# Gated cross-attention and mixture-of-experts kernel: ones matmuls at the start, bias rows split on GpSimd, first key block quantised in halves, x normalised earlier

### Which function is being tuned?

```
h = layernorm(x)                                   # x: 1024 x 256
q = h @ Wq + bq                                    # 16 heads of 16
k, v = split(ctx @ Wkv + bkv)                      # ctx: 6404 x 256
q, k, v = fake_quant_int8(q, k, v)                 # k: one scale for each row and head
attn = fake_quant_uint8(softmax(q @ k.T / 4))
x = x + tanh(g_xattn) * ((attn @ v) @ Wp + bp)
x = x + tanh(g_ffn) * moe(layernorm(x))            # 64 experts, top 8, and a shared one
```

### What was edited?

- TensorE runs 40 matmuls of ones with ones at the start, and 30 more after the first weights' low part, before block 0; they write a PSUM bank that isn't in use yet.
- The key bias is loaded to 65 partitions by ScalarE's queue, which also loads the identity and, after the first weights' copy, x. GpSimd makes the three bias rows, at partitions 0, 32 and 64, in five operations; VectorE's five are gone.
- Block 0 takes its key tiles in the order 0, 1, 2, 3, each with its bias; VectorE quantises tiles 0 and 1 after their half is done, then tiles 2 and 3.
- VectorE normalises x and finishes h right after block 0's low parts; the square root's table is loaded by ScalarE ahead of the first weights, and its square root comes ahead of block 1's high part.
- The memsets of `kT` are spread: one buffer on VectorE at the start, one on GpSimd after block 0's split, one after block 2's.

```diff
--- before.py
+++ after.py
@@ -32,6 +32,7 @@
 NEAR = 3
 STORES = 2
 PARTS = 3
+BKROWS = 32 * (PARTS - 1) + 1
 QR = PARTS * HD
 VT = 4 * NC
 TAILM = LASTW // 4
@@ -61,7 +62,7 @@
 LN255 = 5.541263545158426
 LN_EPS = 1e-5
 QMIN = 1e-8
-VAR1, VAR2 = 7, 6
+VAR1, VAR2 = 3, 6
 
 
 def last_axis(ap, n):
@@ -201,8 +202,8 @@
             kept[n] for n in ("wp", "wps", "bp", "gates", "tgates", "router", "qT", "q0"))
         turned, h, hT, wq, bq, qf, qint, qturn, qscale, qinv = (
             pre[n] for n in ("turned", "h", "hT", "wq", "bq", "qf", "qint", "qturn", "qscale", "qinv"))
-        early = turned[0:PARTS, 1].rearrange("p a b n -> p (a b n)").bitcast(F32)
-        bk, bkr, bkl = (early[:, n * D:(n + 1) * D] for n in range(3))
+        early = turned[0:BKROWS, 1].rearrange("p a b n -> p (a b n)").bitcast(F32)
+        bk, bkr = (early[:, n * D:(n + 1) * D] for n in range(2))
         ctx_hi, ctx_lo, kq, kr1 = (pre[n] for n in ("ctx_hi", "ctx_lo", "kq", "kr1"))
         klo = [pre["klo0"], pre["klo1"]]
         vint, vwords, wkv, wkv_hi, wkv_lo, kint, amax, kscale, kinv, kscale_first = (
@@ -235,7 +236,7 @@
             sem(n) for n in ("x_in", "wk_in", "wv_in", "bk_in", "bv_in", "q_in", "ffn_in"))
         ctx_in = [sem(f"ctx_in{n}") for n in range(NC)]
         first_in, hi_first, lo_first = sem("first_in"), sem("hi_first"), sem("lo_first")
-        made = sem("made")
+        made, made_dve, ident_in, bsteps, k_half = (sem(n) for n in ("made", "made_dve", "ident_in", "bsteps", "k_half"))
         identb_ready, bk3_ready = sem("identb_ready"), sem("bk3_ready")
         w_hi, w_lo = sem("w_hi"), sem("w_lo")
         hi_ready = sem("hi_ready")
@@ -359,6 +360,7 @@
             def near(c):
                 if c == 0:
                     sp.wait_ge(made, 6)
+                    sp.wait_ge(made_dve, 1)
                 sp.wait_ge(turned_taken, c + 1)
                 w = width(c)
                 for u in range(0 if c < NC - 1 else 1, NEAR):
@@ -378,13 +380,10 @@
             sp.dma_start(wkv[:, :, 0:D], io["Wkv"][0]).then_inc(wk_in, 16)
             first = io["ctx"][0:D * KC].rearrange("(p k n) -> p k n", p=P, k=KD)
             sp.dma_start(raw(0, slice(0, D)), first[:, :, 0:D]).then_inc(first_in, 16)
-            sp.dma_start(bk, io["bkv"][:, 0:D].broadcast_to([PARTS, D])).then_inc(bk_in, 16)
             sp.dma_start(raw(0, slice(D, KC)), first[:, :, D:KC]).then_inc(ctx_in[0], 16)
-            sp.dma_start(ident[:, :], io["eye"]).then_inc(bk_in, 16)
             load(1)
             sp.dma_start(wkv[:, :, D:2 * D], io["Wkv"][1]).then_inc(wv_in, 16)
             sp.dma_start(bv[:, :], io["bv"]).then_inc(bv_in, 16)
-            sp.dma_start(x[:, :], io["x"]).then_inc(x_in, 16)
             load(2)
             sp.dma_start(wq[:, :, :], io["Wq"].rearrange("(k p) n -> p k n", p=P)).then_inc(q_in, 16)
             sp.dma_start(bq[:, :], io["bq"].broadcast_to([P, D])).then_inc(q_in, 16)
@@ -429,8 +428,18 @@
         def _(pool):
             pool.memset(ones[:, :], 1.0).then_inc(made, 1)
             pool.memset(bk3[:, :].bitcast(U32), 0).then_inc(made, 1)
+            pool.wait_ge(bk_in, 16)
+            pool.wait_ge(made, 2)
+            hi, mid = (t.bitcast(BF16)[:, 1::2] for t in (bk, bkr))
+            lower, low = slice(32, BKROWS), slice(64, BKROWS)
+            pool.tensor_scalar(bk3[0:1, :], hi[0:1, :], 1.0, 0.0, ALU.mult, ALU.add).then_inc(bk3_ready, 1)
+            for at in (slice(32, 64), low):
+                pool.tensor_tensor(bkr[at, :], bk[at, :], hi[at, :], ALU.subtract).then_inc(bsteps, 1)
+            pool.wait_ge(bsteps, 2)
+            pool.tensor_scalar(bk3[32:33, :], mid[32:33, :], 1.0, 0.0, ALU.mult, ALU.add).then_inc(bk3_ready, 1)
+            pool.tensor_tensor(bk3[low, :], bkr[low, :], mid[low, :], ALU.subtract).then_inc(bk3_ready, 1)
+            pool.wait_ge(bk3_ready, PARTS)
             pool.memset(qT[:, :, :].rearrange("p a n -> p (a n)").bitcast(U32), 0).then_inc(made, 1)
-            pool.memset(kT[:, 0:2, :].rearrange("p a n -> p (a n)").bitcast(U32), 0).then_inc(made, 1)
             pool.memset(q0[:, :].bitcast(U32), 0).then_inc(made, 1)
 
             def split_low(c):
@@ -453,9 +462,10 @@
                                    ALU.subtract).then_inc(parts_ready, 1)
 
             split_low(0)
-            pool.memset(kT[:, 2, :].bitcast(U32), 0).then_inc(made, 1)
+            pool.memset(kT[:, 0, :].bitcast(U32), 0).then_inc(made, 1)
             split_low(1)
             split_low(2)
+            pool.memset(kT[:, 1, :].bitcast(U32), 0).then_inc(made, 1)
             for c in range(NC):
                 if c == 0:
                     pool.wait_ge(k_first, 1)
@@ -566,19 +576,24 @@
                 nc.scalar.copy(turned[:, c % 2].bitcast(U32)[:, :, :, 0:w],
                                pt[:, :, :, :].bitcast(U32)[:, :, :, 0:w]).then_inc(turned_taken, 1)
 
+            act.dma_start(bk, io["bkv"][:, 0:D].broadcast_to([BKROWS, D])).then_inc(bk_in, 16)
+            act.dma_start(ident[:, :], io["eye"]).then_inc(ident_in, 16)
+            act.wait_ge(made, 1)
+            nc.scalar.activation(ln2[:, 1:2], ones[:, 0:1], ACT.Sqrt)
             act.wait_ge(wk_in, 16)
             nc.scalar.copy(wkv_hi[:, :, 0:D], wkv[:, :, 0:D]).then_inc(w_hi, 1)
+            act.dma_start(x[:, :], io["x"]).then_inc(x_in, 16)
             act.wait_ge(first_in, 16)
             nc.scalar.copy(ctx_hi[:, 0, :, 0:D], raw(0, slice(0, D))).then_inc(hi_first, 1)
             split_high(0)
+            act.wait_ge(qsteps, VAR1)
+            nc.scalar.activation(ln[:, 1:2], ln[:, 0:1], ACT.Sqrt).then_inc(root, 1)
             split_high(1)
             act.wait_ge(wv_in, 16)
             nc.scalar.copy(wkv_hi[:, :, D:2 * D], wkv[:, :, D:2 * D]).then_inc(w_hi, 1)
             split_high(2)
             act.wait_ge(k_taken, 1)
             nc.scalar.copy(kq[:, 0], kint[:, :, :]).then_inc(k_first, 1)
-            act.wait_ge(qsteps, VAR1)
-            nc.scalar.activation(ln[:, 1:2], ln[:, 0:1], ACT.Sqrt).then_inc(root, 1)
             act.wait_ge(bv_in, 16)
             for c in range(NC):
                 if c == 2:
@@ -594,7 +609,7 @@
                     act.wait_ge(q_turned, 1)
                     nc.scalar.copy(qturn[:, :, :].rearrange("p k n -> p (k n)"),
                                    pq[:, 0:P].bitcast(BF16)).then_inc(q_taken, 1)
-                    act.wait_ge(made, 5)
+                    act.wait_ge(made, 4)
                     nc.scalar.copy(q0[0:HD, :], pq[0:HD, 0:KC // 8].bitcast(BF16)).then_inc(q_taken, 1)
                     act.wait_ge(q_taken, 1)
                     for part in range(PARTS):
@@ -734,17 +749,16 @@
                     return nc.tensor.matmul(out[:, i, :], ones[:, :], bk3[:, :], start=False, stop=True)
 
                 if c == 0:
-                    keys(0)
-                    pe.wait_ge(lo0_ready, 1)
-                    pe.wait_ge(lo1_ready, 1)
-                    keys(2)
-                    pe.wait_ge(bk3_ready, 1)
-                    pe.wait_ge(made, 2)
-                    add_bias(0)
-                    add_bias(2)
-                    for i in (1, 3):
+                    for i in range(tiles(0)):
+                        if i == 2:
+                            pe.wait_ge(lo0_ready, 1)
+                            pe.wait_ge(lo1_ready, 1)
                         keys(i)
+                        if i == 0:
+                            pe.wait_ge(bk3_ready, PARTS)
                         mm = add_bias(i)
+                        if i == 1:
+                            mm.then_inc(k_half, 1)
                 else:
                     for i in range(tiles(c)):
                         keys(i)
@@ -777,14 +791,22 @@
                                                      parts[part][:, i * D + g * P:i * D + (g + 1) * P], identb[:, :])
                 mm.then_inc(turned_ready, 1)
 
+            def stay_awake(n, out=pgu[:, 3, 0:P]):
+
+                for _ in range(n):
+                    nc.tensor.matmul(out, ones[:, :], ones[:, :], start=True, stop=True)
+
+            pe.wait_ge(made, 1)
+            stay_awake(40, pq[:, 0:P])
             pe.wait_ge(w_lo, 1)
+            stay_awake(30, pq[:, 0:P])
             project_k(0)
 
             for c in range(1, NC + 1):
                 if c < NC:
                     project_k(c)
                 if c == 2:
-                    pe.wait_ge(bk_in, 32)
+                    pe.wait_ge(ident_in, 16)
                     pe.wait_ge(h_ready, 1)
                     for k in range(KD):
                         mm = nc.tensor.transpose(pq[:, k * P:(k + 1) * P], h[:, k * P:(k + 1) * P], ident[:, :])
@@ -916,10 +938,6 @@
                         weigh(u - LAG_PV, 0)
                     if u >= LAG_PV and c >= WG:
                         weigh(u - LAG_PV, c - WG + 1)
-            def stay_awake(n, out=pgu[:, 3, 0:P]):
-
-                for _ in range(n):
```

(55 more changed lines are left out.)

### What did one profiled run look like?

The page is one execution under the profiler, slowest core; times in us unless marked ns, Lnnn a source line. Parts: engine busy times, 40 slices in busy tenths (PEclk is TensorE's granted clock), DMA queues, the critical chain, the costliest instruction groups (busy, mean ns, idle before and its releaser), DMA issues.

```text
span 304.0 us, 6136 instructions; the slowest of 8 cores (298.1 to 304.0 us)
## 1 busy us (share of the span) xinstructions
PE 264.6 (87%) x2441; PEld 201.8 (66%) x2441; DVE 258.5 (85%) x425; ACT 210.6 (69%) x202; POOL 211.1 (69%) x163
## 2 busy tenths in 40 slices
PE   0596899999999997877788888888888899899996
PEld 0595688888888884434455555555555698688885
DVE  1969988999899889999899999999899976676641
ACT  3323524444544459999989999999999886866641
POOL 9639576777777559889978888889978964322220
PEclk9999999999999999999799999999799897999999
DMA  6899158544377443688849774444400029993000
GB/s 159 231 381 278 23 125 180 109 106 105 82 150 135 106 99 85 78 144 178 205 88 206 171 183 81 83 82 84 83 0 2 2 65 302 328 344 131 2 2 17
DMA packets 22403, 39.65 MB, mean 130 GB/s; under 512 B 4195, under 2 KB 16886, under 8 KB 21750
## 3 DMA queue, kind: packets, MB, share of 16 engines
q1 hardware_dynamic: 14342, 32.03, 43.4%
q10 hardware_dynamic: 8032, 7.23, 9.9%
HBM read 29.11 MB, written 8.32 MB: 123 GB/s over the span
## 4 chain that ended last, share of the span: by engine, by line
PE 47%; DVE 34%; POOL 7%; ACT 6%; issue 2%; DMA 1%; SPq 1%; DVEq 0%; POOLq 0%; ACTq 0%
DVE s L1142 23%; POOL pT L510 6%; PE pt L776 5%; PE pacc L1004 5%; ACT e L629 3%; PE pk L85 3%; PE pk L86 3%; PE pk L87 3%; PE pv L85 3%; PE pv L86 3%; PE pv L87 3%; PE ps L844 3%; PE pgu L85 2%; PE pgu L87 2%; PE pgu L86 2%; PE pw L872 2%
## 5 line engine op out<-in xcount | busy, mean ns | idle before, releaser
L1142 DVE TENSOR_SCALAR_CACHE_REDUCE s<-ps 128x1024 f32<-128x1024 f32 (+2 forms) x112 | 117.3, 1107 | 2.6 <-PE ps L844 2.1
L510 POOL TENSOR_SCALAR pT<-words 128x2048 bf16<-128x2048 uint8 (+1 forms) x56 | 87.3, 1577 | 8.6 <-ACT words L636 4.3
L629 ACT ACTIVATE e<-s,bias,sq 128x6404 uint8<-128x6404 f32 x15 | 86.0, 5730 | 1.6 <-POOL bias L479 0.8
L844 PE MATMUL ps<-kT,qT 128*128 128x512 bf16 (+2 forms) x208 | 63.4, 384 | 16.7 <-DVE s L1142 11.6
L557 ACT ACTIVATE vT<-pv,bv 128x512 f32<-128x512 f32 (+1 forms) x25 | 15.7, 677 | 42.8 <-PE pv L87 42.8
L449 POOL TENSOR_TENSOR kr<-kq 128x1024 f32<-128x1024 f32 (+1 forms) x13 | 24.3, 1873 | 27.3 <-DVE kq L1093 27.2
L844 PEld LDWEIGHTS ps<-kT,qT 128*128 128x128 bf16 x208 | 13.8, 99 | 39.1 <-DVE s L1142 32.1
L85 PE MATMUL pk<-wkv_hi,ctx_hi 128*128 128x256 f32 x94 | 30.8, 327 | 3.3 <-DVE kint L1086 3.3
L889 PEld LDWEIGHTS po<-v,pT 128*128 128x128 bf16 (+1 forms) x832 | 26.6, 96 | 9.7 <-POOL pT L510 6.3
L872 PEld LDWEIGHTS pw<-ident,e 128*128 128x128 f32 x184 | 24.3, 150 | 11.1 <-issue 2.8
L872 PE MATMUL pw<-ident,e 128*128 128x128 f32 x184 | 30.0, 289 | 1.0 <-DVE s L1142 0.6
(11 more groups left out here) (199 smaller groups left out, 617.6 us busy)
## 6 DMA issues: line engine op xcount, KB each, us to landing
w<-in_experts SPq DMA_DIRECT2D x16, 768.0 KB, 10.8
kT<-kT_parts SPq DMA_DIRECT2D x13, 600.4 KB, 6.6
vT<-in_ctx SPq DMA_DIRECT2D x11, 512.0 KB, 10.7
kT_parts<-turned ACTq DMA_DIRECT2D x11, 384.0 KB, 6.9
kT_parts<-turned ACTq DMA_DIRECT2D x11, 240.0 KB, 4.9
kT<-turned SPq DMA_DIRECT2D x36, 48.0 KB, 4.5
wkv<-in_Wkv SPq DMA_DIRECT2D x2, 256.0 KB, 5.1
vT<-in_ctx SPq DMA_DIRECT2D x2, 256.0 KB, 4.7
```

Source lines behind the costliest of these rows:

```text
L510: nc.gpsimd.tensor_scalar(*unpacking(u % 2, g), 1.0, 0.0, ALU.mult, ALU.add).then_inc(unpacked, 1)
L629: nc.scalar.activation(e8[:, u % 2, :], s[:, u % 2, :], ACT.Exp, bias=bias[:, u % 2:u % 2 + 1], scale=sq[:, u:u + 1], accum_out=sums[:, u: ...
L844: mm = nc.tensor.matmul(ps[:, piece_buffer(u, c), b - a:b - a + m], qT[:, u, :], kT[:, u % NEAR, b:b + m], start=True, stop=True)
L1142: nc.vector.tensor_scalar(s[:, j, a:a + w], ps[:, piece_buffer(u, c), 0:w], 1.0, None, ALU.mult, ALU.max, accum_out=smax[:, j, c:c + 1]).t ...
```

### What were the times without the change?

| | us |
|---|---|
| time before, median of 3 | 304.76 (304.75 to 305.01) |
| the profiled execution's own time | 305.85 |
| its span on the slowest core (core 7) | 304.0 |
| spans of the eight cores | 298.1 to 304.0 |
| busy on core 7: TensorE, VectorE, ScalarE, GpSimd | 264.6, 258.5, 210.6, 211.1 |

### What was expected?

TensorE was taken to limit the projection stage only from 36.3 us, with the chain before it through VectorE. Block 3's keys about 5.6 us earlier, less 0.7 for a late x, gave 299.9 us, range 298.0 to 302.4.

### Did it help?

Slower: a run takes 1.5% more time than it did.

The changed kernel takes 309.40 us (median of 5, 307.75 to 310.79) where the kernel before took 304.76 in the same session: slower, ratio 1.0148, 95% interval 1.0117 to 1.0179.

A forecast was written before the change was run, and what follows sets the result against it.

The forecast's parts named there:

- 5.6 us of gain: Start of block 3's keys on TensorE: forecast at 30.6 us instead of 36.29, about 5.6 us earlier.
- a late x: VectorE waits in order for x, whose transfer starts after the first weights and may land late: 0.7 us taken off.
- the 18.9: End of block 1's keys on TensorE, 3.4 us after their start; block 1's quantisation then takes 3.7 us, to 22.7.
- 15.5 us: Start of block 1's keys, after GpSimd's bias rows (9 to 10), qT clear 0.95, split 0.97, kT clear 2.76, split 1.3.
- Blocks 0's halves and h are done by then on VectorE, in its waits: VectorE before block 1's quantisation ends at 22.7 us: this work was taken as finished by then, inside its waits.
- extra work lowering it: Part of the slower case: TensorE's extra early work lowers the granted clock; time then near 306, chance of slower 0.07.
- the fast spacing: Block 0 on TensorE: after the ones matmuls, its matmuls go at 0.28 us instead of the recorded 0.41.
- The strongest way named for the other side: Small GpSimd operations cost 2 us each, low halves 5 us later, clock lowered: near 306 us; chance of slower 0.07.

### Why was the prediction wrong?

The prediction was 299.9 us, from 5.6 us of gain less 0.7 for a late x; the change took 309.4 us where 304.8 was measured before. The main cause is that VectorE, which does its work in order, came to block 1's maxima at 25.8 us (median of the cores) and not at the 18.9 at which the prediction let them start; before it was 21.95. TensorE's keys of block 2 wait for that work, so they began at 30.4 instead of 25.9 us. Two things held VectorE, and each was taken away alone: with x's normalisation put back behind block 0 the kernel took 304.76 us, with one GpSimd memset moved to VectorE it took 305.84, with both 302.65.

In medians of the eight cores, block 1's keys were forecast for 15.5 us and began at 17.65; from there to block 2's keys 7.2 us were forecast and 12.7 measured, and from there to block 3's keys 7.9 and 9.3. So the largest miss, 5.5 us, lies on VectorE between the keys of blocks 1 and 2.

- **The step that failed: "Blocks 0's halves and h are done by then on VectorE, in its waits".** That put VectorE's work into gaps without laying it out in order. x, sent behind the first weights while other loads kept the DMA engines 0.94 busy (6.0 to 14.4 us on the slowest core), landed 7.1 to 8.5 us after its issue, at 11.8 to 14.5 us, and VectorE stood for it 3.0 to 4.3 us on the eight cores. Behind the wait come statistics, a round trip to ScalarE for the square root, and h, all ahead of block 1's low part and of block 0's quantisation. Putting only the normalisation back, with its square root, gave 4.6 us; the prediction had taken off 0.7 for a late x. The wait for x is not all of the 4.6: with the memset moved, loading x first as well (and the memset and the identity's load at other places) brought the time from 305.84 to 304.19 us (their intervals overlap), and putting the normalisation back instead brought it to 302.65.
- **The same move on ScalarE, which the prediction left out.** The square root sits ahead of block 1's high part, so that copy started at 15.34 us instead of 9.96 (the slowest core of each; 14.5 and 10.5 in the median), and GpSimd's split of block 1, forecast to end near 15.5, ran to 17.7 on the slowest core. This lay hidden behind the first: on all eight cores TensorE waited for VectorE's half of block 1's low part, which ended 0.75 us after GpSimd's. With the normalisation and the square root back, block 1's keys started at 14.0 in the median instead of 17.7. ScalarE's share was not measured by itself.
- **The memsets were priced as GpSimd's time only.** The last one, 2.76 us, held VectorE's scale operation of 32 values: 3.24 or 3.25 us on seven of eight cores instead of 0.2. Moving the one memset gave 3.6 us. The Trainium skill (SBUF — State Buffer, Who interferes with whom) says that VectorE's tensor_scalar can use a pair of ports that it shares with GpSimd, and that whichever issues first keeps the pair for its whole instruction; the trace agrees on the hold, as the operation ended 0.04 us after the memset on the slowest core, but not on the order. There the operation is recorded as starting 0.45 us before the memset that held it. The kernel before already had a long one: VectorE's first bias row ended at 11.70 us, 0.14 us after a memset of GpSimd that began ahead of it, at 8.80 (core 7; start us, us, instruction):

```profile
9.62 2.08 DVE L1048 TENSOR_SCALAR bk<-turned,ident 3x256 bf16<-3x256 bf16 x1
```

- **The clock, which the prediction brought up only as extra work lowering it.** Here it fell with idleness. After idle stretches of 3.8 to 3.9 us, seven cores worked on block 2's keys in part at a granted clock of 0.50, the 1.2 GHz level (mean 0.71 to 0.83 from block 2's keys to block 3's); the eighth, after 1.7 us, stayed at 1.00. From block 2's keys to block 3's took 8.45 us there, 9.1 to 9.3 on four cores and 10.4 to 10.5 on three. Before it was 10.34, with h's steps in that stretch. So the low clock took back 0.7 to 0.9 us on four cores and 2.0 on three, of the 1.9 us that moving h out of the stretch had brought on the eighth. Idle time and clock don't go together one to one: without the ones matmuls a core's clock fell (mean 0.82) after 1.8 us, and with x loaded first one stayed at 1.00 after 2.1. That idleness is the reason is read from these rows and was not tested alone.
- **The ones matmuls.** The prediction counted on the fast spacing for block 0, and on seven cores it came with block 0's first matmuls: the block took 3.6 to 3.9 us. On the slowest core TensorE had stood 2.27 us between the two groups of ones, and block 0 went over to the fast spacing only at 13.4 us (4.7 us for the block). But TensorE then stood 2.9 to 5.7 us ahead of block 1 for VectorE, so the time won was not on the path that counts: without any ones block 0 took 6.1 us in the median, and the kernel 309.71 us, the same.
- **What was right.** From block 3's keys TensorE has no gap to 110 us, and what is late there stays late: from those keys to its end each core took 263.3 to 264.7 us, and 263.3 to 267.8 before. The keys began 3.5 us later in the median (39.70 instead of 36.21) and 5.0 on the latest core. The spans of the two traced executions differ by only 2.0 us (306.0 and 304.0): the slowest core before was the one that took longest behind block 3's keys (267.8), and the changed kernel's traced execution was the fastest of its five. GpSimd's bias rows came when they were forecast or sooner: 0.4 to 0.7 us each on the slowest core, less than the 1 us said, and done at 6.0 to 8.6 us on the eight cores. With the normalisation put back block 1's keys began at 14.0 us, and with the memset moved too at 15.0 (medians), near the 15.5 forecast. The strongest way named for the other side, GpSimd's small operations at 2 us, isn't what happened.

Even with both causes taken away the gain was 2.1 us and not 5.6. There VectorE reached block 1's maxima at 20.2 us on the core read, against the 18.9 forecast, and h's steps were again between the keys of blocks 2 and 3, which lay 10.34 us apart or a little more on all eight cores where 7.9 were forecast. Loading x first and keeping the normalisation ahead gave 304.19 us: beside GpSimd's other memset h's product then took 2.5 to 2.8 us on six cores (0.41 without), and the scale operation 1.5 and 2.3 on the other two. How much of that is the normalisation's own work was not separated. One more cost was left out of the prediction and stays unpriced: in the changed kernel and all its variants ScalarE's copy of the first weights began at 4.9 to 5.5 us in the median, against 4.1 before. The key bias for 65 partitions and the identity are now loaded beside these weights, but no run puts those loads back, so the reason is not shown.

### What carries over to other kernels?

Work moved ahead "into a wait" has to be laid out on each engine that runs in order, with the landing time of its input as a loaded queue gives it: everything queued behind it waits too, also on the engine that does only one small step of it. A long memset on GpSimd isn't free filler while VectorE has short operations on the chain; put it where VectorE has none, or on VectorE inside a wait that exists anyway. And a gap on TensorE can be paid twice: here, behind idle stretches of 3.8 to 3.9 us, the next stretch took 0.7 to 2.0 us longer at the lower clock than on the core that kept the full one.

### What did the runs show of the hardware that was not expected?

- An operation that waits can lose its turn. In the changed kernel VectorE's scale operation started, by the record, 0.49 to 0.51 us before the end of GpSimd's split on all eight cores (core 5: 19.10, the split until 19.60). On seven cores GpSimd's next operation, a memset right behind the split, still went first: 3.24 or 3.25 us. On one core the operation slipped in between: 0.53 us. Without the ones matmuls it was again seven held (3.24 to 3.73 us) and one not (0.53). What decides it is not shown. Cores 6 and 7, where x came at the same time (12.8 and 12.7 us), are 2.25 us apart at block 2's keys for it (27.37 and 29.62).
- Two memsets side by side did not hold each other: in the run with the normalisation back and the last memset on VectorE, core 7 showed 2.73 us from 10.55 on VectorE beside 2.77 us from 10.47 on GpSimd, both their usual length.
- x's 128 KB landed 2.0 to 2.3 us after the issue when they were the first transfer of their queue (issued at 0.7 us), and 7.1 to 8.5 us after it in the changed kernel, issued at 4.6 to 6.5 us once the first weights were in.
